# Reordering the streams of a one-core kernel: inverse norms, a last addition, list writes, a first count and an exponential change places

### What does this kernel compute?

```python
def _L0_conv_ref(x, W, b):              # x: 4 x 128 x 1024
    xn = x / max(norm over channels, EPS)
    sim = relu(einsum('bcn,bcm->bnm', xn, xn)) ** 2
    t = einsum('oc,bcn->bon', W, x) + b
    return einsum('bnm,bcm->bcn', sim, t)

def _L0_ffn_ref(x, edge_index, ...):    # 4096 tokens, 524288 edges, 4 heads, 4 experts
    h = (x @ W_gat)
    src, dst = edge_index plus self loops
    e = leaky_relu(a_src[src] + a_dst[dst])
    alpha = exp(e - segment_max(e, dst)) / segment_sum(...)
    agg = segment_sum(h[src] * alpha, dst) + b_gat
    scores = layernorm(agg).mean over heads
    w, topk_i = softmax(top 2 of scores)
    for ei in range(4):
        out += gate[ei] * (gelu(x @ W1[ei] + b1[ei]) @ W2[ei] + b2[ei])

x = x + _L0_conv_ref(layernorm over channels of x, W, b)
t = tokens of x
t = t + _L0_ffn_ref(layernorm of t, ...)
```

### What does the change do?

Four things move; nothing is computed differently. SyncE issues the write of block pair i + 1 ahead of the loads of pair i (with one semaphore for each write, since two are now under way). On VectorE `inverse1(7)`, `inverse2(4)` and `inverse2(6)` and the last chunk's addition move ahead in the stream (`inverse1(7)` ahead of the wait for the lists, `add_conv_last` right behind the slots), and only 8 of the first 64 low planes are filled ahead of the last inverse instead of all 64; the other 56 come after it. On TensorE the first count stands behind all of chunk 0's experts instead of among them. On ScalarE the exponential of gather group 2 comes two experts later, that of group 3 comes behind the last copies of Y and `scale(1)`, and the small exponentials of the second and third part are placed later too.

```diff
--- before.py
+++ after.py
@@ -312,7 +312,7 @@
         s_hotf = sem("hot_row_loaded")
         s_d = sem("dve_done")
         s_cold = sem("cold_listed")
-        s_coldw = sem("cold_written")
+        s_coldw = [sem(f"cold_written{i}") for i in range(BLOCKS // 2)]
         s_all = sem("block_lists_loaded")
         s_slot = sem("slots_ready")
         s_G = [sem(f"gathered{g}") for g in range(GROUPS)]
@@ -429,11 +429,15 @@
             load(b1_row[:, :], b1.rearrange("e (f p) -> (e f) p", p=P), s_wts)
             load(b2_row, b2.rearrange("(a e) c -> a (e c)", a=1).to_broadcast([3, EXPERTS * C]), s_wts)
 
-            for i in range(BLOCKS // 2):
-                sp.wait_ge(s_cold, i + 1)
-                sp.dma_start(cold_d[2 * i:2 * i + 2].rearrange("k p s -> p k s"), cold[:, 2 * i:2 * i + 2, :]).then_inc(s_coldw, 16)
-                sp.wait_ge(s_coldw, 16 * (i + 1))
-                for k in (2 * i, 2 * i + 1):
+            PAIRS = BLOCKS // 2
+            for i in range(PAIRS + 1):
+                if i < PAIRS:
+                    sp.wait_ge(s_cold, i + 1)
+                    sp.dma_start(cold_d[2 * i:2 * i + 2].rearrange("k p s -> p k s"), cold[:, 2 * i:2 * i + 2, :]).then_inc(s_coldw[i], 16)
+                if i == 0:
+                    continue
+                sp.wait_ge(s_coldw[i - 1], 16)
+                for k in (2 * i - 2, 2 * i - 1):
                     sp.dma_start(listed[k * BP:(k + 1) * BP, :], cold_d[k:k + 1].rearrange("a p s -> a (p s)").to_broadcast([BP, BW])).then_inc(s_all, 16)
 
             feat_v = feat_d.rearrange("(t p) f -> p t f", p=P)
@@ -775,11 +779,10 @@
                     pe.wait_ge(s_conv, J - 1)
                     experts(0, 0, 1)
                 elif i == STEPS + VAR2 + 1:
-                    experts(0, 1, 3)
+                    experts(0, 1)
                     pe.wait_ge(s_small, SMALLS)
                     mm(hist_ps, zero_b[:, :], zero_b[:, :], start=True, stop=False).then_inc(s_hist, 1)
                     count_hot(0)
-                    experts(0, 3)
                 j = (i - SPREAD2) // MT - 1
                 if j >= 0 and (i - SPREAD2) % MT == 0:
                     pe.wait_ge(s_rec2, j + 1)
@@ -998,24 +1001,23 @@
             hidden(5, 0, 1)
             outputs(4)
             finish_gate(0)
+            hidden(5, 1, 3)
             weights(2)
-            hidden(5, 1, EXPERTS)
-            finish_exp(1)
+            hidden(5, 3, EXPERTS)
             hidden(6, 0, 1)
             outputs(5)
-            hidden(6, 1, 3)
-            finish_gate(1)
-            hidden(6, 3, EXPERTS)
+            finish_exp(1)
+            hidden(6, 1, EXPERTS)
             hidden(7, 0, 1)
             outputs(6)
-            hidden(7, 1, 2)
+            finish_gate(1)
+            hidden(7, 1, EXPERTS)
+            outputs(7)
+            scale(1)
             weights(3)
-            hidden(7, 2, EXPERTS)
-            scale(1)
-            outputs(7)
-            finish_exp(2)
             for j in range(2, 5):
                 scale(j)
+            finish_exp(2)
             finish_gate(2)
             scale(5)
             for j in LATE:
@@ -1324,37 +1326,33 @@
             for k in range(0, BLOCKS, 2):
                 take_block(k)
                 V.sem_inc(s_cold, 1)
-                if k == 2:
+                if k == 0:
                     inverse1(6)
             inverse2(3)
             hot_fields()
             list_flags()
 
+            inverse1(7)
             dve.wait_ge(s_all, 16 * BLOCKS)
-            for c in range(0, 4, 2):
-                take_mine(c)
-            inverse1(7)
-            for c in range(4, 12, 2):
+            for c in range(0, 6, 2):
                 take_mine(c)
             inverse2(4)
-            for c in range(12, NB, 2):
+            for c in range(6, NB, 2):
                 take_mine(c)
             dve.wait_ge(s_d, done[0])
             chain(V.tensor_scalar(mine[:, :], mine[:, :], pbase[:, 0:1], None, ALU.subtract))
             take_group(0)
-            take_group(1)
             inverse2(5)
-            take_group(2)
-            take_group(3)
+            for g in range(1, GROUPS):
+                take_group(g)
+            inverse2(6)
             fill_slots()
             slot_fields()
+            add_conv_last()
             group_flags()
-            one_hots_lo(0, 0, HB // 2)
-            inverse2(6)
             features(0, J - 1)
             step(V.tensor_reduce(lnb_h[:, :], lnb[:, :].rearrange("p (h e) -> p e h", e=EXPERTS), AX.X, ALU.add))
-            add_conv_last()
-            one_hots_lo(0, HB // 2, HB)
+            one_hots_lo(0, 0, 8)
             inverse2(7)
             features(J - 1, J)
             dve.wait_ge(s_F, 2)
@@ -1614,6 +1612,7 @@
                 dve.wait_ge(s_d1, DENSE_KEY_STEPS + 3 + 3 * (i + 1))
 
 
+            one_hots_lo(0, 8, HB)
             one_hots_hi(0)
             penalty()
             one_hots_lo(1)
```

### What does the profiler show before the change?

One profiled execution on the slowest core, in us unless ns is written; L12 is line 12 of the kernel. 1 busy time (PEld: TensorE's weight loads), 2 busy tenths in 40 slices (PEclk: granted clock), 3 DMA queues, 4 the chain that ended last, 5 costly groups with the idle time before them and its releaser, 6 DMA issues.

```text
span 411.3 us, 6642 instructions
## 1 busy us (share of the span) xinstructions
PE 370.7 (90%) x2018; PEld 253.9 (62%) x2018; DVE 325.9 (79%) x1385; ACT 214.7 (52%) x418; POOL 216.8 (53%) x251
## 2 busy tenths in 40 slices
PE   5989999999895899938999999999995988995996
PEld 3735566565552645424598599568963746663996
DVE  0499999999963999997905999995936788838887
ACT  3457777877674386604201541444125285763980
POOL 3123172737140230101677777777777777789820
PEclk9989999999999799976989999999997999998999
DMA  6930000000252000002011101110112011200014
GB/s 229 403 100 3 0 2 1 2 2 0 45 80 39 3 0 0 2 1 31 9 7 10 9 10 8 8 9 9 9 8 11 10 7 8 9 7 0 1 38 168
DMA packets 14521, 13.36 MB, mean 32 GB/s; under 512 B 8715, under 2 KB 12563, under 8 KB 14102
## 3 DMA queue, kind: packets, MB, share of 16 engines
q1 hardware_dynamic: 10390, 11.64, 9.9%
q0 software_dynamic: 4096, 1.32, 5.5%
HBM read 10.42 MB, written 2.52 MB: 31 GB/s over the span
## 4 chain that ended last, share of the span: by engine, by line
DVE 35%; POOL 32%; PE 13%; issue 11%; DMA 7%; ACT 1%; SPq 1%; POOLq 0%; DVEq 0%
POOL G L584 32%; DVE work L1110 6%; DVE work L1106 6%; PE bank L817 6%; DVE work L1048 5%; DVE work L1044 4%; DMA cold_d<-work 4%; DVE half_k L1044 2%; DVE work L1166 2%; PE bank L691 2%; PE bank L634 1%; DVE work L1299 1%; PE bank L649 1%; DMA work<-cold_d 1%; DVE work L1267 1%
## 5 line engine op out<-in xcount | busy, mean ns | idle before, releaser
L584 POOL DMA_INDIRECT G<-feat_d,slot_s x128 | 132.2, 1033 | 48.6 <-issue 38.7
L939 ACT ACTIVATE hid<-bank,b_sb 128x512 f32<-128x512 f32 x64 | 43.0, 691 | 91.5 <-PE bank L691 91.5
L691 PE MATMUL bank<-xc,w_sb 128*128 128x512 f32 (+1 forms) x128 | 65.7, 642 | 8.7 <-ACT hid L939 8.7
L747 PE MATMUL bank<-work 128*128 128x512 f32 x128 | 67.5, 611 | 3.4 <-POOL work L525 1.8
L703 PEld LDWEIGHTS bank<-w_sb,hid 128*128 128x128 f32 x512 | 62.7, 198 | 10.6 <-issue 9.8
L703 PE MATMUL bank<-w_sb,hid 128*128 128x128 f32 x512 | 64.3, 283 | 0.0
L903 ACT ACTIVATE work<-bank 128x512 f32<-128x512 f32 x64 | 38.3, 601 | 20.7 <-PE bank L739 19.9
L713 PE MATMUL bank<-work 128*128 128x128 bf16 x396 | 47.3, 298 | 0.8 <-DVE work L1273 0.8
L713 PEld LDWEIGHTS bank<-work 128*128 128x128 bf16 x396 | 46.0, 117 | 1.7 <-DVE work L1273 1.0
L691 PEld LDWEIGHTS bank<-xc,w_sb 128*128 128x128 f32 x128 | 23.1, 204 | 32.9 <-ACT hid L939 19.2
L1267 DVE TENSOR_SCALAR work<-lo_b 128x264 bf16<-128x264 bf16 x192 | 30.6, 248 | 15.6 <-PE bank L713 14.9
(11 more groups left out here) (216 smaller groups left out, 595.6 us busy)
## 6 DMA issues: line engine op xcount, KB each, us to landing
work<-in_L_ffn_edge_index SPq DMA_DIRECT2D x2, 2048.0 KB, 14.2
x_sb<-in_x SPq DMA_DIRECT2D x4, 512.0 KB, 15.1
G<-feat_d,slot_s POOLq DMA_INDIRECT x128, 2.8
out<-x_sb SPq DMA_DIRECT2D x8, 256.0 KB, 2.1
work<-cold_d SPq DMA_DIRECT2D x8, 192.0 KB, 4.3
w_sb<-in_L_ffn_W SPq DMA_DIRECT2D x1, 512.0 KB
w_sb<-in_L_ffn_W SPq DMA_DIRECT2D x2, 256.0 KB
feat_d<-F SPq DMA_DIRECT2D x1, 280.0 KB, 6.4
```

The source lines that it names most:

```text
L584: pool.indirect_dma_start(out=G[:, g * S + i, :], out_offset=None, in_=feat_d[:, :], in_offset=bass.IndirectOffsetOnAxis(ap=slot_s[:, g, i ...
L691: mm(bank[f][:, :], w1_sb[:, e, f * P:(f + 1) * P], xc[:, bass.ds(j * CH, CH)], start=True, stop=True).then_inc(s_hid, 1)
L747: mm(bank[B_OUT + k2 % 2][:, :], tT[:, b * MT + m2, :], sim2[:, (i - LAG) % 4, :], start=(m2 == 0), stop=(m2 == MT - 1)).then_inc(s_out, 1)
L939: A(hid[:, e % 2, f, :], bank[f][:, :], ACT.Gelu, bias=b1_sb[:, e, f:f + 1]).then_inc(s_gelu, 1)
```

### What were the times without the change?

| what | us |
|---|---|
| median of 3 executions (412.1 to 463.13) | 413.78 |
| the profiled execution, its own time | 413.21 |
| its span | 411.3 |
| TensorE busy with matmuls | 370.7 (90%) |
| VectorE busy | 325.9 (79%) |
| ScalarE busy | 214.7 (52%) |
| GpSimd busy | 216.8 (53%) |
| VectorE finds the last block list loaded at | 129.98 |
| slots ready (end of L1198) at | 175.88 |
| last chunk's addition (L1090) starts at | 183.97 |
| first gather (L584) issued at | 196.77 |
| first exponential of the attention shares (L954) ends at | 312.88 |
| exponentials of gather group 2 (L948) end at | 335.12 |
| exponential of the second part's shares (L954) at, table load before it | 343.41 |
| last copies of Y (L944) | 383.37 to 385.39 |
| a table load of ScalarE (ACT_TABLE_LOAD) | 1.28 |
| the 64 steps' first products after the wait for the block lists: granted TensorE clock in 130 to 140 | 0.66 |
| granted clock in 180 to 190 | 0.51 |

### Did it help?

Change in run time: +1.3%.

The changed kernel takes 417.4 us (median of 4 executions, 416.27 to 417.71), the kernel before on the same chip 412.96 us: a ratio of 1.0133, 95% interval [1.0084, 1.0182]. It is slower, by 4.4 us in the medians and by 1.3% in the ratio. One execution of the kernel before took 463.13 us, in a slower state of the chip; such executions are left out of every ratio here, so a ratio is not quite the quotient of the two medians. The profiled execution spans 414.3 us (411.3 before).

The account below looks back on a forecast made before the run. The end was taken to hang on the last gather group's exponential, 5.5 us later less 1.5 of slack: about 4 us slower, less any uncounted TensorE gain. Forecast 416 us, range 409 to 421.5, within 2% at 0.85.

Parts of the forecast that it names:

- The block lists come 5 us earlier, both waits for inverses go, and the last addition is 11 us earlier: First stage: early writes bring VectorE's lists about 5 us earlier, TensorE's 6.1 and 5.9 us waits go, last addition 184 to 173.
- The first count only 3 to 6 us earlier, since 56 low planes follow the last inverse: Second stage: 56 of the first 64 low planes take VectorE 8.6 us after the last inverse, so the count gains 3 to 6.
- A new wait of 4 us before the second count, since TensorE has fewer experts in between: Second stage: VectorE needs 20 us for 128 planes, TensorE has about 15 us of one chunk's experts; it waits 4 us.
- TensorE 6 to 8 us ahead after the second and third count: End of the second stage: TensorE 6 to 8 us earlier than before after the second count, the same after the third.
- More table loads behind the copies give back 4 to 6 us, and the experts end near 376: Third stage: table loads and small exponentials behind copies of Y cost 4 to 6 us; experts end near 376, before 384.5.
- Group 3's exponential 5 to 6 us later, less a slack of 1.5 us: Third stage, last gather group: exponential ends near 381, before 375.3; its chain had some 1.5 us slack; about 4 us slower.
- The strongest way to the other side: TensorE keeps 11 us and the kernel takes 406: Planes and table loads hide behind experts, which end by 367; about 406 us. Faster by over 2% was given 0.06.

### Why was the prediction right, and where it missed?

The prediction said 416 us, a little slower, and 417.4 was measured (412.96 before on that chip). The main line of its mechanism held: the front of the kernel gets faster, more than half of that is lost before the counts, and the end goes by the last gather group's exponential, which ScalarE now issues too late. Two of its terms were mis-sized and a third was missing, and they cancelled; that part is luck.

**The main cause is ScalarE's new order.** With only that stream put back in the changed kernel, it took 402.75 us, 0.983 of the kernel before; with only that stream changed in the kernel before, it took 421.91 us, 1.031 of it (the kernel before took 410.38 us on that chip). Everything else in the change is worth -1.7%, ScalarE's order costs 3.1%, and together they make +1.4% where the whole change measured +1.3%.

**How it costs.** In the kernel before, the last group's exponential starts as soon as VectorE has its logits (the gathers land late), TensorE waits 4.13 us for ScalarE, and then has 208 transposes without a hole. In the changed kernel the gathers are early (the last one is issued at 352.0 instead of 366.7), but the exponential stands behind the last copies of Y (2.06 us), scale(1) (2.44 us) and a table load (1.28 us); VectorE idles 6.04 us in front of the last sums, and from the end of the exponential 22.7 us of sums, scores, gates and scaling pass (378.3 to 400.95) before the last 64 transposes may run. TensorE, whose experts end 9.9 us earlier than before, gives it all back in a wait of 9.28 us and at a low clock. The exponential ends 4.5 us later than before and so does the kernel, both counted from the start of VectorE's second pass over the edge list (the edge pass), or 4.9 us if the 0.4 us by which that pass was shorter in the changed kernel's trace are added. With that exponential alone moved ahead of the copies and scale(1), the ratio fell from 1.0133 to 1.0063; the intervals overlap at their edges.

In all eight traces the span ends 35.2 to 36.0 us after this exponential, though it ends anywhere between 345.0 us (ScalarE's stream put back) and 365.0 us (that stream alone changed) from the edge pass. In five of them TensorE waits 4.2 to 9.3 us in front of its last 64 transposes, and there the exponential's chain sets the end. In the other three, which are the kernel before and the runs with all or three of ScalarE's places back, TensorE's transposes have no wait above 1.4 us, and the chain keeps up with them.

**What it depends on.** The exponential's input was late too: VectorE waits 5.83 us for the second part's gate exponential, moved behind chunk 6's copies of Y, and the last logits stand behind those gates. With the gate exponential, group 3's exponential and the third part's small exponential back in their places, the time was 408.27 us, 0.988 of before. By the traces 4.2 us remain against the run with all of ScalarE's stream put back, and the traces lead to group 2's exponential: two experts later, it makes VectorE's sums, the share exponential and the scores late by 3.7 us, and the gate exponential in its old place then waits 3.68 us for them.

The steps one by one:

- *The block lists come 5 us earlier, both waits for inverses go, and the last addition is 11 us earlier.* Held. VectorE found the lists loaded 5.1 us earlier from the edge pass (its wait fell from 9.9 to 1.9 us), TensorE's waits for inverses fell from 13.3 to 0.5 us, and the last addition came 11.8 us earlier. A new wait of TensorE for that addition, 4.3 us, was not in the prediction.
- *The first count only 3 to 6 us earlier, since 56 low planes follow the last inverse.* Held: 4.3 us, 56 planes in 8.85 us. With 16 of them moved ahead, the first count came another 1.7 us earlier.
- *A new wait of 4 us before the second count, since TensorE has fewer experts in between.* The wait came, 3.9 us, and for the reason given: with the first count put back among the experts, TensorE did not wait in front of the second count. But the later count is no loss. With it put back TensorE waited 7.0 us in front of the first count, against 1.9 and 3.9, and the second count started about 1.3 us later. VectorE's planes were behind TensorE's experts in either order.
- *TensorE 6 to 8 us ahead after the second and third count.* Too much: 5.5 and 5.4 us by the marks, nearer 5.1.
- *More table loads behind the copies give back 4 to 6 us, and the experts end near 376.* Mis-sized. A lead of 5.4 us at the third count and the removed wait with its slow clock (4.13 and about 1.5 us) make 11.0 us; the transposes started 9.9 us earlier, at 373.0 of the trace. So about 1 us was given back, not 4 to 6. In the time of the trace before, that is an end of the experts at 374.6, where 376 was forecast: the smaller lead and the smaller loss nearly cancelled. With ScalarE's old order in the changed kernel the transposes started within 0.6 us of the same mark (352.4 from the edge pass, 352.6 to 353.0 with the new order).
- *Group 3's exponential 5 to 6 us later, less a slack of 1.5 us.* Its place came out exactly: 5.2 us from the end of the experts to the end of the exponential were forecast, 5.3 measured (373.0 to 378.3). With the experts earlier than forecast it was only 4.5 us later (4.9 with the 0.4 us). The slack did not show in the end, since from the exponential's end to the span's end both kernels take 36.0 us: 64 transposes behind the wait took 10.19 us, where at the rate of the 208 before (23.6 us) they take 7.3, so 2.9 us went to a granted clock of 0.50 in 397 to 405 us and 0.85 in 405 to 411. The prediction put that slow clock at nothing. The sum came out near the truth because an exponential less late was joined by it.
- *The strongest way to the other side: TensorE keeps 11 us and the kernel takes 406.* It did not come: TensorE was no more than 5.5 us ahead at the counts. With ScalarE's order put back the time was 402.75 us, below that price, though TensorE was only 4.9 us ahead at the second count. What kept the gain was ScalarE's old order, with which the last group's exponential ended at 345.0 us from the edge pass instead of 357.9.

Page against trace: the Trainium skill, "ScalarE: Activation LUTs", section "What ACT_TABLE_LOAD costs", gives a load of about 1283 ns and a drain of about 1380 ns with it for every switch of sets. The load agrees with this trace (1.28 us); the drain does not show, as the load at 376.25 starts within 0.02 us of the end of scale(1), and the exponential at 377.55 right behind it. Here the measurement decides. The same page's section "Table sets: the hidden batching unit" says that cheap functions such as copy are in every set; the trace agrees, since the scaling copies (L973) that follow the exponential at 377.55 have no load before them. So at the end of this kernel a switch between Gelu and exponential costs 1.28 us each way (loads at 360.54 and 362.08 around the gate exponential), and one from exponential to copy nothing.

What stays open: what the 16 planes are worth in time (the ratio's interval of 0.015 is wider than the 1.5 us that the trace shows), and how the 9 us of the three places divide among them beyond the 3 us or so of group 3's exponential, since the gate exponential alone was not tried. Group 2's exponential was not put back alone either; its part is read from traces. And the gain of 1.7% of everything else was not taken apart: which of the early writes, the inverses and the last addition brings it is not shown.

### What carries over to other kernels?

When a wait goes away, ask which chain pays for it. Moving an exponential out of TensorE's way is free only while the end does not hang on its result. Here the move took away a wait of 4.13 us and brought waits of 11.2 us at the end, and the changed kernel took 1.013 of the time before with ScalarE's new order and 0.983 with the old one.

Place an in-order engine's small instructions by what stands behind them on the other engines, not by how much they disturb the engine that issues them. Here 0.74 us of exponential held up some 23 us of sums, scores, gates and scaling.

Compare two traces from a mark ahead of the change, and check that mark too. Here VectorE was already 1.9 us ahead at the start, and the mark chosen showed only 1.5 us of it, because one trace had a short wait for a load just there.

### What did the runs show of the hardware?

TensorE's granted clock falls in a wait, and the price lands on the work behind it: after 9.28 us without a matmul the clock of 397 to 405 us was 0.50, its lower level of 1.2 GHz, and 64 transposes took 0.159 us each, against 0.114 us each in the unbroken run of 208 before the change, at a clock of 0.96 to 1.00. With ScalarE's old order the transposes had one wait of 1.25 us, and the 160 behind it took 18.13 us, 0.113 us each. So in the changed kernel's trace the hole of 9.3 us cost about 12.

The price varies. In three more traces with the same hole (9.26 to 9.29 us: ScalarE's new stream alone, 24 instead of 8 low planes ahead of the last inverse, the first count back among the experts) the 64 transposes behind it took 8.96, 9.12 and 9.16 us, so 1.7 to 1.9 us above the 7.3 of the unbroken run. In the run with group 3's exponential ahead of the copies the hole was 4.21 us, and they took 9.04.
